# A mixture-of-experts layer on eight cores: the warm-up of TensorE moved behind ScalarE's first activation, with half as many columns again

## The chip, the cores and the metric

One Trainium2 chip, all eight NeuronCores. Each core takes 8 of the 64 sequences and runs the same program on them; the cores exchange nothing. The metric is the device time in microseconds of the slowest core, as the median over executions.

## The reference, cut to what matters

For each of 64 sequences (64 tokens of 256 features) three two-layer networks are evaluated: one of five experts, chosen by the sequence's label, and two shared ones. A gate, computed from the first token, weighs them; the input is added.

```python
def _dense(x, wi_, wo_):
    return jax.nn.relu(x @ wi_) @ wo_
s0 = _dense(x, swi[0], swo[0])
s1 = _dense(x, swi[1], swo[1])
h = jax.nn.relu(jnp.einsum('bsd,bdf->bsf', x, wi[type_label]))
eo = jnp.einsum('bsf,bfd->bsd', h, wo[type_label])
gate_in = jnp.concatenate([eo[:, 0], s0[:, 0], s1[:, 0]], axis=-1)
w = jax.nn.softmax(jax.nn.relu(gate_in @ g1) @ g2, axis=-1)
return x + eo * w[:, 0] + s0 * w[:, 1] + s1 * w[:, 2]
```

Everything is f32. The hidden width is 1024.

## The kernel before, in words

A core holds its 8 sequences as 512 tokens, with the features on the partitions in two chunks (DC = 2), and the hidden features in eight chunks of 128 (FC = 8). Every engine has its order of work written out by hand; semaphores tie them together. TensorE computes the first shared network "A" first, then the experts in four units (two of pairs with one label, "duos", and two of "twins" with labels of their own), then the second shared network "B" and the gate.

Most products are made of split operands. A matrix is split into an upper part, rounded to the fast format fp32r, and the rest: ScalarE writes the upper part (`upper`, line 570), VectorE subtracts it (`lower`, line 678), and TensorE adds three products (hi·hi, hi·lo, lo·hi; `hidden_split`, line 311, and `project_A`, line 330). The first two hidden chunks of A (PLAIN = 2) are not split: they are multiplied in plain f32 straight from the raw data (lines 434 to 444), and the profile shows each plain product as two records.

The opening is what the change and the prediction touch:

- SP issues the loads in this order: x chunk 0, the first piece of swi[0], x chunk 1, the second piece of swi[0], three more pieces of swi[0], two halves of swo[0] (semaphores `x_loaded`, `wiA_loaded`, `woA_loaded`).
- GpSimd writes a tile of ones (line 254, `ones_done`).
- ScalarE loads its function table and does a first activation of one column of the ones (line 587), which sets `warmed`; no engine waits for `warmed` in the kernel before.
- TensorE waits for the ones and does one warm-up product of the ones with a column of them broadcast to 512 columns (line 432), into the bank `hid[3]`, whose content is never read. Then come the plain products (line 439): for each chunk c they wait for x and the weight piece of c.
- After that TensorE runs `hidden_A(2)`, `(3)`, `(4)` (18 products of 512 columns, line 311) and `project_A(0)` (line 330). `hidden_A(2)` needs both halves of x and the third piece of swi[0] split. `project_A(0)` needs the first half of swo[0] split (`lower(A_WO)`) and hidden chunk 0 split.
- ScalarE, in order: `x_hi` (line 590), `upper` of three pieces of swi[0], `relu_A(0)`, `(1)`, `(2)` (line 540), then `upper(A_WO)` once `woA_loaded[0]` is up, and so on. VectorE follows it with `lower` and `low_A` in the same order, after it has sorted the labels.

```python
relu_A(0)
relu_A(1)
relu_A(2)
act.wait_ge(woA_loaded[0], 16)
upper(A_WO)
relu_A(3)
```

Of the kernel before, what the change touches and what calls it, by code (L numbers as in the profile page):

```python
# [14 lines left out]
P = 128  # L15
# [24 lines left out]
GROUP = 32  # L40
GROUPS = P // GROUP
HIDS = 4
WARMUP = 1
FOUR = FC // 2


# [49 lines left out]
def build(nc):  # L96
# [14 lines left out]
    with ctx:  # L111
        def sb(name, shape, dt=F32):
            return ctx.enter_context(nc.sbuf_tensor(name, shape, dt))

        def bank(name):
            return ctx.enter_context(nc.psum_tensor(name, [P, 512], F32))

        def sem(name):
            return ctx.enter_context(nc.semaphore(name))
# [26 lines left out]
        ones = sb("ones", [P, P])  # L146
# [15 lines left out]
        hid = [bank(f"hid{i}") for i in range(HIDS)]  # L162
# [19 lines left out]
        ones_done, warmed = sem("ones_done"), sem("warmed")  # L182
# [116 lines left out]
        def _(pe):  # L299
# [115 lines left out]
            def project_twins(u):  # L415
# [11 lines left out]
                                       skip_group_check=True)  # L427
                mm.then_inc(unit_done, 1)

            pe.wait_ge(ones_done, 1)  # L430
            for _ in range(WARMUP):
                pe.matmul(hid[HIDS - 1][:, :], ones[:, :], ones[:, 0:1].to_broadcast([P, 512]), start=True, stop=True)

            for c in range(DC):
                pe.wait_ge(x_loaded[c], 16)
# [100 lines left out]
        def _(act):  # L536
# [31 lines left out]
            def upper(k):  # L568
                src, hi, _, a, b = PIECES[k]
                act.activation(hi[:, a:b], src[:, a:b], ACT.Copy).then_inc(w_hi_done, 1)  # L570
# [310 lines left out]
```

## Time and profile before

| | us |
|---|---|
| median of 3 runs | 93.32 |
| lowest, highest | 93.2, 103.06 |
| profiled execution | 93.22 |
| span of its slowest core (core 2) | 91.1 |
| spans of its cores, fastest to slowest | 90.5 to 91.1 |
| TensorE busy, of the span | 84.1 (92%) |
| VectorE, ScalarE, GpSimd busy | 40.1, 34.7, 20.7 |

The span runs from the first to the last instruction of a core. Times inside it are in microseconds from its start. A record of a matrix product reaches past the start of the next one, as products are pipelined; the distance from start to start is what one takes of the engine.

### The profile page before, as it was taken

How to read it: one execution, taken by the hardware profiler on the slowest of the kernel's cores; microseconds unless marked ns; L12 is line 12 of the kernel's file. 1: busy time of each engine (PE TensorE's matmuls, PEld its weight loads, DVE VectorE, ACT ScalarE, POOL GpSimd, SP SyncE). 2: the span in 40 equal slices, each digit the busy share in tenths (PEclk: the TensorE clock that was granted, in tenths of full speed). 3: DMA queues.
4: the chain of work that ended last, by engine and by line, in shares of the span. 5: the costliest groups of instructions: out<-in, count | busy, mean ns of one | idle time of the engine just before them, and what ended most of it. 6: DMA issues, size and time to landing. Idle time of an engine off the chain costs nothing.

```text
span 91.1 us, 1378 instructions; the slowest of 8 cores (90.5 to 91.1 us)
## 1 busy us (share of the span) xinstructions
PE 84.1 (92%) x536; PEld 64.6 (71%) x536; DVE 40.1 (44%) x77; ACT 34.7 (38%) x57; POOL 20.7 (23%) x27
## 2 busy tenths in 40 slices
PE   5369999999999999999999999999999999999940
PEld 2034486987366999867999393866688899689930
DVE  0079968977500001820328531258445352108940
ACT  4152866425312224821256351978152420121000
POOL 1002778509754000004801504000300000000000
PEclk9999999999999999999999999999999999999999
DMA  0999999999999999999999999870013400000043
GB/s 16 255 229 291 288 327 345 324 327 367 352 331 324 345 331 363 345 342 306 352 335 338 372 376 372 238 228 13 0 58 89 141 0 0 0 0 7 0 159 71
DMA packets 5462, 20.40 MB, mean 224 GB/s; under 512 B 976, under 2 KB 2384, under 8 KB 3664
## 3 DMA queue, kind: packets, MB, share of 16 engines
q0 software_dynamic: 1920, 13.11, 42.0%
q1 hardware_dynamic: 3120, 6.89, 25.2%
q10 hardware_dynamic: 416, 0.32, 1.2%
q8 instruction: 4, 0.07, 0.3%
q14 instruction: 2, 0.02, 0.0%
HBM read 19.27 MB, written 1.05 MB: 223 GB/s over the span
## 4 chain that ended last, share of the span: by engine, by line
PE 90%; DMA 4%; issue 1%; DVE 1%; SPq 0%
PE hid L311 21%; PE out_bank L330 13%; PE hid L400 8%; PE hid L365 8%; PE job_bank L425 8%; PE out_bank L349 7%; PE hid L439 7%; PE job_bank L380 7%; PE job_bank L349 6%; DMA raw<-swi_in 4%; PE hid L412 2%; PE job_bank L496 1%; PE hid L513 1%; PE hid L485 1%; DVE twin_h L819 1%
## 5 line engine op out<-in xcount | busy, mean ns | idle before, releaser
L661 DVE SCALAR_TENSOR_TENSOR h_lo<-hid,h_hi 128x512 fp32r<-128x512 f32 x18 | 12.3, 690 | 12.3 <-ACT h_hi L540 11.6
L678 DVE TENSOR_TENSOR home_lo<-raw,home_hi 128x1024 fp32r<-128x1024 f32 (+1 forms) x13 | 14.1, 1104 | 6.9 <-ACT home_hi L570 6.6
L540 ACT ACTIVATE h_hi<-hid 128x512 fp32r<-128x512 f32 x18 | 10.7, 596 | 14.5 <-PE hid L311 9.8
L570 ACT ACTIVATE home_hi<-raw 128x1024 fp32r<-128x1024 f32 (+1 forms) x13 | 12.1, 954 | 2.1 <-DMA raw<-swi_in 2.0
L311 PE MATMUL hid<-x_hi,home_hi 128*128 128x512 f32 x28 | 11.7, 418 | 0.0
L311 PE MATMUL hid<-x_lo,home_hi 128*128 128x512 f32 x28 | 11.0, 392 | 0.0
L311 PE MATMUL hid<-x_hi,home_lo 128*128 128x512 f32 x28 | 10.9, 391 | 0.0
L330 PE MATMUL out_bank<-home_hi,h_hi 128*128 128x256 f32 x32 | 9.6, 300 | 0.2 <-issue 0.2
L258 POOL DMA_INDIRECT raw<-wo_in,row_of x6 | 6.2, 1029 | 14.1 <-PE job_bank L425 12.7
L330 PE MATMUL out_bank<-home_hi,h_lo 128*128 128x256 f32 x32 | 9.0, 282 | 0.0
L330 PE MATMUL out_bank<-home_lo,h_hi 128*128 128x256 f32 x32 | 9.0, 282 | 0.0
L296 POOL DMA_INDIRECT e_rows<-unit_out,row_to x4 | 4.7, 1176 | 17.2 <-ACT unit_out L576 16.9
L661 DVE SCALAR_TENSOR_TENSOR duo_lo<-hid,duo_hi 128x512 fp32r<-128x512 f32 x2 | 1.4, 692 | 16.4 <-ACT duo_hi L540 16.4
L258 POOL DMA_INDIRECT raw<-wi_in,row_of x6 | 6.0, 999 | 10.6 <-DVE row_of L729 7.5
L439 PE MATMUL hid<-x_raw,raw 128*128 128x512 f32 x8 | 6.1, 929 | 2.2 <-DMA raw<-swi_in 2.2
L400 PE MATMUL hid<-raw,xs_raw 128*64 128x512 f32 x32 | 7.7, 605 | 0.0
L365 PE MATMUL hid<-xs_raw,raw 128*128 128x128 f32 x64 | 7.7, 276 | 0.0
L365 PEld LDWEIGHTS hid<-xs_raw,raw 128*128 128x128 f32 x64 | 7.4, 192 | 0.4 <-issue 0.4
L330 PEld LDWEIGHTS out_bank<-home_hi,h_hi 128*128 128x128 f32 x32 | 6.1, 190 | 2.2 <-issue 2.2
L425 PE MATMUL job_bank<-raw,h_plain 128*64 128x256 f32 x64 | 7.3, 382 | 0.0
L439 PEld LDWEIGHTS hid<-x_raw,raw 128*128 128x128 f32 x8 | 2.4, 313 | 6.6 <-DMA x_raw<-x_in 3.7
L311 PEld LDWEIGHTS hid<-x_hi,home_hi 128*128 128x128 f32 x28 | 5.3, 188 | 1.4 <-issue 0.6
(103 smaller groups left out, 140.1 us busy)
## 6 DMA issues: line engine op xcount, KB each, us to landing
raw<-swo_in SPq DMA_DIRECT2D x2, 512.0 KB, 8.2
raw<-swi_in SPq DMA_DIRECT2D x1, 1024.0 KB
raw<-swo_in SPq DMA_DIRECT2D x1, 1024.0 KB
raw<-swi_in SPq DMA_DIRECT2D x3, 256.0 KB, 6.3
g_sb<-g_in SPq DMA_DIRECT2D x1, 768.0 KB
x_raw<-x_in SPq DMA_DIRECT2D x2, 256.0 KB, 4.2
xs_raw<-xt_in SPq DMA_DIRECT2D x1, 512.0 KB, 5.4
e_out<-e_rows SPq DMA_DIRECT2D x1, 512.0 KB, 4.0
```

The source lines that it names most:

```text
L258: pool.indirect_dma_start(raw_job[j][i][:, :], None, w, bass.IndirectOffsetOnAxis(row_of[:, j:j + 1], 0)).then_inc(gathered[j][i], 16)
L311: mm = pe.matmul(hid[q % HIDS][:, 0:n], w[:, o:o + P], x[:, c, x0:x0 + n], start=(c == 0 and i == 0), stop=(c == DC - 1 and i == 2))
L330: mm = pe.matmul(A_to[k], h[:, f, k * P:(k + 1) * P], w[:, f * D:(f + 1) * D], start=(f == 0 and i == 0 and k % 2 == 0), stop=(f == FC - 1 ...
L349: mm = pe.matmul(B_to[k], h[:, f, k * P:(k + 1) * P], w[:, f * D:(f + 1) * D], start=(f == 0 and i == 0), stop=(f == FC - 1 and i == 2))
L365: mm = pe.matmul(hid[q % HIDS][:, g * PT:(g + 1) * PT], raw_job[j][0][:, o:o + P], xs_raw[:, c, x0:x0 + PT], start=(g == 0 and c == 0), st ...
L400: mm = pe.matmul(to[i * S:(i + 1) * S], xs_raw[:, c, x0:x0 + S], w[:, half, c], start=(c == 0), stop=(c == DC - 1), skip_group_check=True)
L425: mm = pe.matmul(unit_bank(u)[i * S:(i + 1) * S, 0:D], h_plain[:, f, i * S:(i + 1) * S], raw_job[j][1][:, f * D:(f + 1) * D], start=(f == ...
L439: mm = pe.matmul(hid[f][:, :], raw_A[0][:, o:o + P], x_raw[:, c, :], start=(c == 0), stop=(c == DC - 1), skip_group_check=True)
L540: act.activation(to, frm, how).then_inc(hid_taken, 1)
L570: act.activation(hi[:, a:b], src[:, a:b], ACT.Copy).then_inc(w_hi_done, 1)
L661: dve.scalar_tensor_tensor(out=to, in0=frm, scalar=0.0, in1=upper_part.bitcast(F32), op0=ALU.max, op1=ALU.subtract).then_inc(h_lo_done, 1)
L678: dve.tensor_tensor(lo[:, a:b], src[:, a:b], hi[:, a:b].bitcast(F32), ALU.subtract).then_inc(w_lo_done, 1)
```

## The change

The warm-up waits for `warmed` too, and it is two products, of 512 and of 256 columns, instead of one of 512. Nothing else differs.

```diff
-WARMUP = 1
+WARMUP = (512, 256)
...
             pe.wait_ge(ones_done, 1)
-            for _ in range(WARMUP):
-                pe.matmul(hid[HIDS - 1][:, :], ones[:, :], ones[:, 0:1].to_broadcast([P, 512]), start=True, stop=True)
+            pe.wait_ge(warmed, 1)
+            for n in WARMUP:
+                pe.matmul(hid[HIDS - 1][:, 0:n], ones[:, :], ones[:, 0:1].to_broadcast([P, n]), start=True, stop=True)
```

## Rows read from the trace of the kernel before

**Rows 1.** Spans and mean granted TensorE clock of the cores.
```profile
core 0: 90.5 us, clock 0.998
core 1: 90.9 us, clock 0.991
...
core 5: 91.1 us, clock 1.000
```

**Rows 2.** The chain that ended last, by engine, core 2.
```profile
PE 90%; DMA 4%; issue 1%; DVE 1%; SPq 0%
```

**Rows 3.** Core 2 in order of time: start, length, engine, line, operation, count, idle before.
```profile
1.00 2.07 PE L432 MATMUL hid<-ones 128*128 128x512 f32 x2 [1.00 <-POOL ones L254]
2.50 0.20 ACT L587 ACTIVATE warm<-ones 128x1 f32<-128x1 f32 x1
...
4.56 6.67 PE L439 MATMUL hid<-x_raw,raw 128*128 128x512 f32 x8 [1.49 <-DMA raw<-swi_in]
...
7.86 0.58 PEld L439 LDWEIGHTS hid<-x_raw,raw 128*128 128x128 f32 x2 [1.13 <-DMA x_raw<-x_in]
...
9.81 0.34 PEld L439 LDWEIGHTS hid<-x_raw,raw 128*128 128x128 f32 x1 [0.52 <-issue]
10.64 0.19 PEld L311 LDWEIGHTS hid<-x_hi,home_hi 128*128 128x128 f32 x1 [0.49 <-issue]
```

**Rows 4.** Core 2 by stretches: stretch, us, PE busy, granted clock, DMA share, GB/s.
```profile
7.00:8.00 1.00, 1.00 (x2) 1.00 0.91 333
```

**Rows 5.** Core 1, TensorE in order of time: first plain product and a later one.
```profile
4.48 1.19 PE L439 MATMUL hid<-x_raw,raw 128*128 128x512 f32 x1 [1.41 <-DMA raw<-swi_in]
...
7.17 0.69 PE L439 MATMUL hid<-x_raw,raw 128*128 128x512 f32 x1
```

**Rows 6.** Core 5, TensorE in order of time: the first and the last two plain records.
```profile
4.96 1.19 PE L439 MATMUL hid<-x_raw,raw 128*128 128x512 f32 x1 [1.88 <-DMA raw<-swi_in]
...
10.21 1.04 PE L439 MATMUL hid<-x_raw,raw 128*128 128x512 f32 x1
...
11.06 0.62 PE L439 MATMUL hid<-x_raw,raw 128*128 128x512 f32 x1
```

**Rows 7.** First plain record on core 7 and on core 3, the earliest and the latest.
```profile
4.22 1.19 PE L439 MATMUL hid<-x_raw,raw 128*128 128x512 f32 x1 [1.15 <-DMA raw<-swi_in]
...
5.25 1.19 PE L439 MATMUL hid<-x_raw,raw 128*128 128x512 f32 x1 [2.18 <-DMA raw<-swi_in]
```

**Rows 8.** Chain of core 1 in order of time: twelve products of 512 columns, of 256 columns.
```profile
17.16 2.75 PE hid L311 x12
19.91 1.43 PE out_bank L330 x12
```

**Rows 9.** Core 0 in order of time: ScalarE's relus and `upper(A_WO)`, TensorE's `project_A(0)`.
```profile
11.14 1.55 ACT L540 ACTIVATE h_hi<-hid 128x512 fp32r<-128x512 f32 x3
12.57 1.07 ACT L570 ACTIVATE home_hi<-raw 128x1024 fp32r<-128x1024 f32 x1
...
14.95 0.38 PE L330 MATMUL out_bank<-home_hi,h_hi 128*128 128x256 f32 x1 [0.64 <-DVE home_lo L678]
```

**Rows 10.** Core 1 in order of time: the same.
```profile
11.24 1.56 ACT L540 ACTIVATE h_hi<-hid 128x512 fp32r<-128x512 f32 x3
13.09 1.06 ACT L570 ACTIVATE home_hi<-raw 128x1024 fp32r<-128x1024 f32 x1 [0.29 <-issue]
...
15.47 0.39 PE L330 MATMUL out_bank<-home_hi,h_hi 128*128 128x256 f32 x1 [0.85 <-issue]
```

**Rows 11.** Core 5 in order of time: `relu_A(2)` and `upper(A_WO)`.
```profile
13.09 0.60 ACT L540 ACTIVATE h_hi<-hid 128x512 fp32r<-128x512 f32 x1 [0.77 <-PE hid L311]
13.59 1.05 ACT L570 ACTIVATE home_hi<-raw 128x1024 fp32r<-128x1024 f32 x1
```

**Rows 12.** The chain's last long piece on core 0, then on core 1.
```profile
81.01 5.86 PE job_bank L349 x48
...
81.53 5.86 PE job_bank L349 x48
```

## The prediction, made before the changed kernel was run

> **What bounds the kernel now.** I read the spans of the cores first, then the chain of waits, then the opening 16 us of several cores in order of time.
>
> The metric is the slowest of eight cores, and the spans lie within 0.6 us [rows 1]: 90.5 on core 0, 90.9 on core 1, 91.1 on core 5, as on core 2. The profiled execution took 93.22 us, so 2.1 us lie around the slowest span; the median of the runs shown, 93.32, is 0.1 above it, and I add 2.1 to a span to get a time. The chain is TensorE for 90% and DMA for 4% [rows 2]; the DMA piece is the first data, for which TensorE sits idle 1.49 us ahead of the plain products of line 439 [rows 3]. So the kernel is a TensorE stream, and what can change is its opening.
>
> In the opening [rows 3] the reader is to see four things on core 2. The warm-up starts at 1.00, as soon as the ones are written, and is over by about 3.1. TensorE then sits until 4.56, when the first x and weights are in. ScalarE's first activation, the one that sets `warmed`, is done at 2.50 + 0.20 = 2.70. And the weight loads go from 0.34 us at 9.81 to 0.19 at 10.64. On core 5 the records of line 439, two to a product, stand 0.85 us apart, 10.21 to 11.06, and the second is shorter by 0.42, half of that [rows 6]: the clock went from its 1.2 to its 2.4 GHz level there, and on core 2 too it did so only about six microseconds after the data came. The granted clock column is 1.00 even at 7 to 8 us [rows 4], so early on I read the level from the steps.
>
> When it rises differs by core. On core 1 the data work starts at 4.48 and the record that starts at 7.17 is already short, 0.69 instead of 1.06 us, so the rise lies near 7.4, 2.9 us in [rows 5]. On core 5 the work starts at 4.96 and the record of 11.06 is the first short one, so the rise lies near 11.1, 6.1 us in [rows 6]. These are the ends of the eight cores.
>
> **The change, part by part.** *The wait on `warmed`* moves the warm-up from 1.00 to 2.70 + 0.05 = 2.75 (0.05 is my estimate of a semaphore's step). Behind it on TensorE are only the warm-up and the plain products, whose data come between 4.2 (core 7) and 5.3 (core 3) [rows 7], so the wait itself delays nothing. ScalarE does not change.
>
> *The matmuls.* The one of 512 columns occupies 1.01 + 0.85 = 1.86 us: its two records last 2.07 in all [rows 3], the second with a tail of 0.21 that the next one would cover (a record of 1.06 every 0.85). One of 256 columns in plain f32 is not in the trace. Its bounds are nothing (if it hid entirely) and 1.7 us (as if it were 512 wide, two steps of 0.85). Where both widths occur, twelve take 2.75 us at 512 and 1.43 at 256 [rows 8], so I take half, 0.85. TensorE is then taken from 2.75 to 2.75 + 1.86 + 0.85 = 5.46 (4.6 to 6.3 at the bounds). No data come after 5.3, so there is no hole, but on core 2 the plain products start at 5.46 instead of 4.56 + 0.13 (the extra length of a first record) = 4.69: 0.77 us later. The bank that is written, hid[3], is next used by `hidden_A(3)`, behind `hidden_A(2)`, which begins at 10.64 [rows 3]: no wait.
>
> *The rise.* Unbroken work now begins at 2.75 instead of 4.2 to 5.3. If the rise comes as long after it as on these cores, 2.9 to 6.1 us, it falls at 5.65 to 8.85 instead of 7.4 to 11.1.
>
> *The plain products' end.* Eight records of 0.85 from 5.46 would end at 12.26 at 1.2 GHz; each microsecond at 2.4 GHz counts double, so with a rise at r they end at (12.26 + r) / 2. The same sum gives (11.89 + 11.1) / 2 = 11.5 on core 5 now, where the last one starts at 11.06 and, halved, takes 0.43 (11.89 is 4.96 + 0.13 + 6.8). With the latest rise, 8.85, it gives 10.55; an early rise ends earlier, but the second half of x and weights does not land before some 7.9 on core 2 (the weight load of line 439 waits until 7.86 [rows 3]), so never under 9.6. That is 0.9 us gained for the core that is now latest.
>
> *What is late next.* `project_A(0)` needs the first half of swo split: ScalarE's `upper(A_WO)` and VectorE's `lower(A_WO)`. On core 0 `upper` starts at 12.57 and line 330 at 14.95, 2.38 later [rows 9]; core 1 has 13.09 and 15.47 [rows 10]. `upper(A_WO)` starts after the last of three conditions. (a) TensorE: on core 5 `relu_A(2)` could only start at 13.09, 1.6 after the plain products' end, and `upper` followed at 13.59 [rows 11]: line 330 comes at end + 1.6 + 0.5 + 2.38 = end + 4.5, now 15.97. (b) ScalarE's own queue: on core 0 the three relus ran back to back from 11.14, and `upper` followed at 12.57; TensorE was ahead, idle 0.64 us before line 330 [rows 9]. (c) The transfer of swo: on core 1 the relus were done by 12.8, and `upper` stood 0.29 us more; the profile says "issue", but the code has only `woA_loaded[0]` there, so I take it for the transfer [rows 10].
>
> After the change (a) gives at most 10.55 + 4.5 = 15.05. By (b) and (c) nothing changes: 14.95 stays on core 0 and 15.47 on core 1. From line 330 on the stream is rigid: core 0 reaches its last long piece at 81.01 and core 1 at 81.53, 66.06 after line 330 on both [rows 9, 10, 12]; so 0.5 us ahead meets no new wait, and this gain is kept to the end. The span is line 330 plus 75.1 (core 5) to 75.6 (core 0).
>
> The sum: cores 2, 3 and 5, now bound by TensorE, fall to about 15.05 + 75.5 = 90.6 or their own (b) and (c); core 1 stays at 90.9 and becomes the slowest. 90.9 + 2.1 = 93.0 us, 0.2 below the profiled execution and 0.3 below the median. Of 0.9 us gained on TensorE's opening some 0.2 to 0.3 reaches the metric.
>
> A rule that speaks against any gain is in the Trainium skill, "TensorE: Matmul & The Clock Gate", section "What's actually happening": the ramp costs less than 1% of a typical span. By the rule the whole ramp is under 0.9 us and no change of it could bring the time below 92.3. The trace disagrees with it here: on core 2 some six microseconds of work at half rate are 3 us, 3.3% of the span. By the row alone there would be more to win than by the rule; the sum above goes by neither, as conditions (b) and (c) cut it sooner.
>
> **The rivals.** *Nothing to measure (93.3).* The transfer of swo sets the end whatever TensorE does. For it: on core 1 it already does, with TensorE idle 0.85 us ahead of line 330, and the slowest of eight fresh draws may well be later than 13.09. Against: on core 0 it was in before 12.57. Landing 0.3 later than on core 1 gives 15.8 + 75.5 = 91.3, 93.4 with the 2.1; the present slowest span gives 93.2.
>
> *More (92.6).* The transfers of all cores land as on core 0: line 330 at about 15.0, span 90.5, time 92.6. For it: core 0 does so. Against: eight cores would have to, and the slowest counts.
>
> *Slower (93.7).* The rise does not follow the warm-up: the overrun into the data is paid and nothing comes back. For it: on cores 2 and 5 the clock took some six microseconds of data work, although a warm-up had run. Against: that warm-up ended 1.5 us before the data, and core 1 rose after 2.9. The place is the plain products, with a start at 5.46. With a rise still at 11.1 they end at (12.26 + 11.1) / 2 = 11.68, line 330 at 16.2, the span at 91.3 to 91.7: time 93.4 to 93.8, as one core of eight is enough. It decides from the point where end + 4.5 passes 15.6 (a span of 91.1): a rise later than about 9.9, over 7.1 us after the warm-up starts. The upper bound of the narrow matmul, 0.85 more, would add 0.4 to that.
>
> **How the numbers follow.** I give the forecast (93.0) 0.5, nothing to measure 0.2, more 0.15, slower 0.12, anything else 0.03. A range of 92.5 to 93.6 leaves out the far part of "slower" and the rest. A measurement tells about 2% from no change, here 1.9 us: none of the cases reaches that on either side. A gain of 1.9 would need line 330 near 13.7, below what (b) allows on any core shown; a loss of 1.9 would need a rise past 12. So faster 0.01, within 2% 0.97, slower 0.02.
>
> **What would show it.** Right: line 432 from about 2.75 to 5.5 with no idle time ahead of line 439; the first short weight load by 5.6 to 8.9 on every core; the three relus back to back on all cores, with `upper(A_WO)` at 12.2 to 13.1; line 330 between 14.6 and 15.5; no new TensorE wait after it. Wrong: weight loads of 0.34 us after 9, line 330 past 15.6 with ScalarE waiting for TensorE, or a stall after line 330. If line 330 comes before 14.5, condition (b) or (c) was read wrongly.

## The result: 103.09 us, 10% slower, though the opening went much as forecast

| | before | after |
|---|---|---|
| median | 93.29 (4 runs) | 103.09 (4 runs) |
| lowest, highest | 93.2, 103.06 | 102.84, 103.32 |
| profiled execution, slowest span | 93.22, 91.1 | 103.24, 101.2 |
| ratio, with its 95% interval | | 1.106 [1.101, 1.112] |

The comparison leaves the one execution of before at 103.06 out. Four executions of each are few, and the experiments show that on other occasions the kernel before takes 103 us in nearly every run; that it did so in only one of four here is part of the 10%. The forecast of 93.0, within 92.5 to 93.6, was wrong, and so were 0.97 for "within 2%" and 0.02 for "slower".

The view to read first is again the spans of the cores with their mean granted clock; it answers to [rows 1].

```profile
core 0: 101.0 us, clock 0.824
core 1: 101.2 us, clock 0.828
...
die 0 (median of its cores): 100.8 us, clock 0.830
die 1 (median of its cores): 100.6 us, clock 0.834
```

All eight cores are 9.0 to 10.5 us longer, and the mean granted clock is 0.83 where it was 0.99 to 1.00. The 40 slices of the profile page say when:

```profile
PEclk9999888888888888888888888888888888888887
```

A slice is 2.5 us. The granted clock is at 0.9 or more for four slices and lower from the fifth to the end. Finer stretches of core 4 place the fall. The columns are the stretch, its us, the busy time of PE, PEld, DVE, ACT and POOL with the number of instructions in brackets, the granted clock, the DMA share and GB/s:

```profile
10.00:11.00 1.00, 0.72 (x3) 0.65 (x4) 0.79 (x3) 0.72 (x2) 0.69 (x2) 1.00 1.09 254
11.00:12.00 1.00, 1.00 (x5) 0.82 (x5) 1.00 (x2) 0.88 (x2) 0.69 (x2) 0.83 0.91 315
12.00:13.00 1.00, 1.00 (x6) 0.82 (x5) 1.00 (x3) 0.95 (x2) 0.79 (x1) 0.81 1.16 397
...
50.00:60.00 10.00, 10.00 (x67) 8.14 (x66) 4.79 (x5) 4.86 (x7) 1.01 (x1) 0.81 0.98 291
```

It falls to 0.81 at 11.1 us and stays there. On cores 2 to 7 it does so between 10.87 and 11.75; cores 0 and 1 are at 0.81 from the moment they leave the 1.2 GHz level, at about 7.8 and 8.9. The steps say the same. Core 1 in the chain that ended last, in order of time:

```profile
2.50 0.21 ACT warm L589
2.71 0.14 issue
2.85 2.90 PE hid L434 x4
5.75 5.48 PE hid L441 x8
11.23 4.73 PE hid L311 x18
15.96 1.63 PE out_bank L330 x12
17.59 3.15 PE hid L311 x12
20.74 1.61 PE out_bank L330 x12
```

Twelve products of 512 columns take 3.15 us where they took 2.75 [rows 8], a ratio of 1.145, though 1 / 0.81 is 1.23. At the lower clock a product takes 3.15 / 12 = 0.2625 us, which is one column a cycle (512 at 0.81 of 2.4 GHz are 0.263); at the full clock it takes 0.229, which is more than the 0.213 of 512 such cycles. Those 0.016 us beyond the columns are gone at the lower clock, so the product grows by less than 1.23; what they are, no run shows. The chain ends on core 1 with the last long piece of line 349:

```profile
91.99 6.54 PE job_bank L349 x48
```

From line 330 (15.79) to it are 76.2 us, where they were 66.06 [rows 9, 10, 12]. That is 10.1 us of the 10.3 between the two spans of core 1, 90.9 and 101.2. The rest nearly cancels: line 330 comes 0.3 later, the last long piece is 0.7 longer, and what follows it is 0.8 shorter.

The opening went much as forecast. TensorE on core 1 in order of time, with the relu and the `upper` behind it:

```profile
2.85 2.90 PE L434 MATMUL hid<-ones 128*128 128x512 f32 x4 [2.85 <-ACT warm L589]
5.54 5.69 PE L441 MATMUL hid<-x_raw,raw 128*128 128x512 f32 x8
...
12.85 0.60 ACT L542 ACTIVATE h_hi<-hid 128x512 fp32r<-128x512 f32 x1 [0.65 <-PE hid L311]
...
13.34 1.05 ACT L572 ACTIVATE home_hi<-raw 128x1024 fp32r<-128x1024 f32 x1
```

The warm-up runs from 2.85 to 5.54 and there is no idle time ahead of line 441, where [rows 3] has 1.49 us. The rise comes at 6.48 (core 7) to 8.87 (core 1). Core 7's weight loads, the last long one and the first short one:

```profile
6.39 0.24 PEld L441 LDWEIGHTS hid<-x_raw,raw 128*128 128x128 f32 x1 [0.52 <-issue]
6.87 0.19 PEld L441 LDWEIGHTS hid<-x_raw,raw 128*128 128x128 f32 x1 [0.24 <-issue]
```

Where the clock did not fall, three cores of four have a span near the predicted one. In the four runs of the changed kernel 14 of 16 pairs of cores had a clock of 0.82 to 0.84. The other two: cores 2 and 3 in one run, at 0.99 and 1.00, with spans of 90.5 and 90.4; cores 4 and 5 in another, at 1.00 and 0.98, with 90.5 and 94.6. So the question is not what the edit costs on its path, but whether it brings the lower clock, and by which part.

### The profile page after: what moved, and what is told of

The parts are those of the page before. It is cut to its first block, busy times and chain, and to the rows that moved or that the text cites. A ratio compares the mean times of both kernels' runs of the same rounds, so it can differ in the third digit from the quotient of the medians.

```text
span 101.2 us, 1383 instructions; the slowest of 8 cores (100.1 to 101.2 us)
## 1 busy us (share of the span) xinstructions
PE 95.6 (95%) x538; PEld 73.9 (73%) x538; DVE 40.1 (40%) x77; ACT 34.7 (34%) x57; POOL 19.6 (19%) x27
## 4 chain that ended last, share of the span: by engine, by line
PE 95%; ACT 1%; DVE 0%; ACTq 0%; issue 0%
PE hid L311 22%; PE out_bank L330 13%; PE hid L400 9%; PE hid L365 9%; PE job_bank L425 9%; PE out_bank L349 7%; PE job_bank L380 7%; PE job_bank L349 6%; PE hid L441 5%; PE hid L434 3%; PE hid L412 2%; ACT L589 1%; PE job_bank L498 1%; PE hid L515 1%; PE hid L487 1%; DVE twin_h L821 0%
## 5 line engine op out<-in xcount | busy, mean ns | idle before, releaser
L542 ACT ACTIVATE h_hi<-hid 128x512 fp32r<-128x512 f32 x18 | 10.6, 597 | 16.9 <-PE hid L311 13.5
L311 PE MATMUL hid<-x_hi,home_hi 128*128 128x512 f32 x28 | 12.9, 462 | 0.0
L311 PE MATMUL hid<-x_lo,home_hi 128*128 128x512 f32 x28 | 12.1, 433 | 0.0
L311 PE MATMUL hid<-x_hi,home_lo 128*128 128x512 f32 x28 | 12.1, 433 | 0.0
L330 PE MATMUL out_bank<-home_hi,h_hi 128*128 128x256 f32 x32 | 10.3, 321 | 0.0
L400 PE MATMUL hid<-raw,xs_raw 128*64 128x512 f32 x32 | 9.3, 711 | 0.0
L365 PE MATMUL hid<-xs_raw,raw 128*128 128x128 f32 x64 | 9.2, 309 | 0.0
L365 PEld LDWEIGHTS hid<-xs_raw,raw 128*128 128x128 f32 x64 | 8.8, 223 | 0.5 <-issue 0.5
L425 PE MATMUL job_bank<-raw,h_plain 128*64 128x256 f32 x64 | 8.9, 439 | 0.0
L330 PEld LDWEIGHTS out_bank<-home_hi,h_hi 128*128 128x128 f32 x32 | 7.0, 219 | 2.2 <-issue 2.0
L425 PEld LDWEIGHTS job_bank<-raw,h_plain 128*64 128x64 f32 x64 | 5.1, 156 | 3.3 <-issue 0.4
L330 PEld LDWEIGHTS out_bank<-home_hi,h_lo 128*128 128x128 f32 x32 | 7.1, 221 | 0.0
```

What stands on the lines that cost most here:

```text
L311: mm = pe.matmul(hid[q % HIDS][:, 0:n], w[:, o:o + P], x[:, c, x0:x0 + n], start=(c == 0 and i == 0), stop=(c == DC - 1 and i == 2))
L330: mm = pe.matmul(A_to[k], h[:, f, k * P:(k + 1) * P], w[:, f * D:(f + 1) * D], start=(f == 0 and i == 0 and k % 2 == 0), stop=(f == FC - 1 ...
L365: mm = pe.matmul(hid[q % HIDS][:, g * PT:(g + 1) * PT], raw_job[j][0][:, o:o + P], xs_raw[:, c, x0:x0 + PT], start=(g == 0 and c == 0), st ...
L400: mm = pe.matmul(to[i * S:(i + 1) * S], xs_raw[:, c, x0:x0 + S], w[:, half, c], start=(c == 0), stop=(c == DC - 1), skip_group_check=True)
L425: mm = pe.matmul(unit_bank(u)[i * S:(i + 1) * S, 0:D], h_plain[:, f, i * S:(i + 1) * S], raw_job[j][1][:, f * D:(f + 1) * D], start=(f == ...
L542: act.activation(to, frm, how).then_inc(hid_taken, 1)
```

## The experiments

**How to read them.** By the mean clocks of the runs the cores 0-1, 2-3, 4-5 and 6-7 go together; in the profiles, apart from cores 0 and 1 above, the two of a pair fall within about 0.3 us of each other, while the pairs of one execution can lie 6 us apart, and all these falls come between 9.8 and 16.5 us into the span. But for four pairs with mean clocks between (0.89 to 0.96), a pair falls then or not at all; the kernel with a stop in the middle, whose mean clock is lowered by the stop, is left out of this. A fallen core's span is mostly 100 to 102 us, an unfallen one's 89 to 93, and since the slowest core counts, one fallen pair of four is enough. So I counted, over all runs of a kernel, the pairs with a mean clock under 0.9. Occasions differ a lot, and each was on a chip of its own but for the last two, so a kernel stands only against the kernel before beside it on the same occasion: 88 of 116 pairs (76%) on the first chip, 120 of 140 (86%) on the second, 16 of 68 (24%) on the third, 54 of 92 (59%) and 40 of 64 (62%) on the fourth, which came twice.

| chip | kernel | pairs fallen | runs with none | median, us | idle |
|---|---|---|---|---|---|
| first | before | 88 of 116 (76%) | 0 of 29 | 103.17 | 0.1 |
| | wait only | 44 of 48 (92%) | 0 of 12 | 103.01 | 0.6 |
| | long, no wait | 9 of 24 (38%) | 1 of 6 | 102.83 | 1.3 |
| | zeros in the warm-up | 47 of 48 (98%) | 0 of 12 | 103.39 | 0.3 |
| | hole and common start | 43 of 48 (90%) | 1 of 12 | 103.71 | 0.0 |
| second | before | 120 of 140 (86%) | 0 of 35 | 103.25 | 0.1 |
| | the change | 46 of 48 (96%) | 0 of 12 | 103.25 | 0.2 |
| | long, data held to 5.25 | 45 of 48 (94%) | 0 of 12 | 103.4 | 0.3 |
| | 1,280 columns from the start | 34 of 52 (65%) | 0 of 13 | 102.99 | 0.9 |
| | no warm-up | 52 of 56 (93%) | 0 of 14 | 103.3 | 0.3 |
| third | before | 16 of 68 (24%) | 6 of 17 | 102.58 | 0.1 |
| | the change, split x zero | 21 of 32 (66%) | 0 of 8 | 103.18 | 0.2 |
| | stop in the middle | 1 of 24 (4%) | 5 of 6 | 109.92 | 0.7 |
| | long, no wait | 3 of 24 (12%) | 4 of 6 | 94.3 | 1.4 |
| | 1,024 columns, no wait | 5 of 52 (10%) | 9 of 13 | 93.92 | 1.0 |
| fourth | before | 54 of 92 (59%) | 0 of 23 | 103.08 | 0.1 |
| | the change | 44 of 48 (92%) | 0 of 12 | 103.19 | 0.2 |
| | late and short | 30 of 56 (54%) | 0 of 14 | 102.95 | 0.3 |
| | 1,408 columns from the start | 14 of 24 (58%) | 0 of 6 | 103.21 | 0.9 |
| | 1,024 columns, no wait | 10 of 32 (31%) | 1 of 8 | 102.56 | 1.5 |
| fourth again | before | 40 of 64 (62%) | 0 of 16 | 103.08 | 0.1 |
| | 1,024, data held to 5.25 | 40 of 56 (71%) | 0 of 14 | 103.12 | 0.6 |
| | 1,024, data free | 2 of 24 (8%) | 4 of 6 | 92.9 | 1.5 |

"Idle" is TensorE's idle time between 6 and 10.5 us, the mean over the eight cores of the profiled execution (4.5 less its busy time by stretches; for before, of the one profile that there is). More on it at the end. The pairs of one run are not independent, and the count of a run is at most four.

**The first chip: which part of the change does it?** The wait alone:

```diff
-WARMUP = (512, 256)
+WARMUP = (512,)
```

> The warm-up waits for `warmed` as in the change, but is one product of 512 columns as before: TensorE is busy from 2.84 to about 4.7, then waits for the data where they land later. In the changed kernel every core but none starts its plain products at 5.53, without a pause, and the granted clock settles at 0.81 on all cores. Theory H (no pause between warm-up and data brings the clock down): most cores have a pause of 0 to 0.6 us, so some cores or runs fall and some don't, 92.5 to 103. Theory L (all cores start their data work at the same instant): the starts spread over 4.7 to 5.3, fewer cores fall, nearer 93. Theory C (the 768 columns of warm-up instead of 512 draw it down by themselves): 512 as before, so no fall, 92.5 to 93.3, clock 0.99 to 1.00.

The longer warm-up alone, at once:

```diff
-            pe.wait_ge(warmed, 1)
```

> The 768 columns of warm-up without the wait: busy from 1.00 to 3.7, then a pause of 0.5 to 1.6 us until the data. Theory C (the columns): the clock falls to 0.81 on all cores, about 103. Theories H and L: the pause and the spread of the starts are those of before, so 93, clock 0.99 to 1.00.

The change with zeros for ones:

```diff
-            pool.memset(ones[:, :], 1.0)
+            pool.memset(ones[:, :], 0.0)
```

> The changed kernel with a tile of zeros instead of ones, so that the warm-up multiplies zeros; the times of all instructions stay. The output does not depend on the tile. Theory C, read as current drawn by the warm-up itself: the clock stays at 1.00 and the time falls to about 92.8. Theories H and L (the place in time of the real work): no difference to the changed kernel, 103, clock 0.83.

And the kernel before with its data work held on every core to one moment by four activations of 512 columns, so that the hole stays but the cores start together:

```diff
+            for i in range(4):
+                act.activation(e_out..., ones[:, 0:1].to_broadcast([P, 512]), ACT.Copy).then_inc(paced, 1)
+                act.wait_ge(paced, i + 1)
...
+            pe.wait_ge(paced, 4)
```

> The kernel before with its warm-up from 1.00 to 2.9, but the plain products wait for four activations of ScalarE that end at about 5.5 on every core: a pause of 2.6 us, and then all cores start their data work together, as in the changed kernel. Theory L (the common start): the clock falls to 0.81 on most cores, about 103. Theory H (no pause): it stays at 1.00; the opening is later by 0.5 to 1.0 us, so 93.5 to 94.5.

Measured: 92, 38, 98 and 90% of the pairs fell, with 76% of before beside them. Before itself had no run here without a fallen pair, so the ratios say nothing (0.997 [0.994, 1.000] for the wait alone). The change with ones was not run on this chip; with zeros in the tile it falls in 98%, so the draw of the warm-up's own products (theory C) is out. The wait with the old 512 columns does nearly the same; the longer warm-up alone does the contrary, though its columns are the change's own. L had expected scattered starts and fewer falls for the wait alone, but the profile has six cores starting their data work at 4.68 to 4.73 and two at 5.08 and 5.09, so this run does not speak against L. The kernel with a hole falls as well, so a missing hole (H) is not needed. What stood was L (the cores begin the data work together) and R (an early rise spares).

**The second chip: common start or early rise?** The change again; the long warm-up without the wait, but with the data held to 5.25 by the same four activations; the warm-up so long that it reaches the data from the start, `WARMUP = (512, 512, 256)` without the wait; and the kernel before without a warm-up, `WARMUP = 0`.

> The changed kernel as it is, beside the kernel before on the same chip, to count in how many pairs of cores (0-1, 2-3, 4-5, 6-7) the granted clock falls to 0.81: so far 14 of 16 pairs with the change and, on another occasion, 88 of 116 without. If the change raises the chance of a fall, some 90 to 100% of the pairs here and clearly more than in the kernel before beside it; if it was the occasion alone, the same share in both.

> The 768 columns of warm-up from 1.00 to 3.7, of which 9 of 24 pairs fell, and then the plain products of all cores together at 5.25. Theory L (the common start of the data work brings the clock down): back to some 90% of the pairs, about 103.5. Theory R (what counts is that the clock rises early, before or at the start of the data work): as without the common start, 30 to 50% of the pairs.

> A warm-up of 1280 columns from 1.00 to about 5.4, without a pause into the data and with the common start of the changed kernel, but the clock should rise at 4 to 7, most cores ahead of the data. Theory L: some 90% of the pairs fall. Theory R: fewer than the 9 of 24 of the shorter one.

> No warm-up at all: the data work starts where the data land, 4.2 to 5.3, from rest. Theory L: as in the kernel before, 76% of the pairs or fewer. Theory R (a longer warm-up that is over early protects): more than in the kernel before, 80 to 100%.

Measured: 96, 94, 65 and 93%, against 86%. The change's own median here is 103.25 as before's is, a ratio of 1.001 [0.998, 1.004]: where before falls in every run, the 10% is not to be seen. Held to 5.25 the long warm-up loses what it had gained. Run into the data from the start it falls less often, with no hole, so again it is not the hole. Without a warm-up the clock rises last (7.2 to 13.5), the cores start scattered (4.21 to 4.82), and 93% fall, which L did not expect.

Two profiles speak against R, pair by pair. With the data held to 5.25, the clock of cores 6 and 7 is up when the data work starts (two weight loads in 0.30 us, where two long ones take 0.50), and yet this pair is the first to fall. Core 6, a weight load and a stretch, then two stretches of core 0 (columns as above), which rises only near 10 us and falls last:

```profile
5.26 0.30 PEld L441 LDWEIGHTS hid<-x_raw,raw 128*128 128x128 f32 x2 [2.05 <-ACT e_out L591]
10.00:11.00 1.00, 1.00 (x4) 0.83 (x5) 0.58 (x2) 0.69 (x2) 0.91 (x1) 0.82 0.94 324
...
12.00:15.00 3.00, 3.00 (x15) 2.48 (x14) 2.34 (x4) 2.19 (x4) 2.39 (x3) 1.00 0.99 332
17.00:20.00 3.00, 3.00 (x15) 2.60 (x15) 2.14 (x12) 0.75 (x2) 0.00 (x0) 0.81 0.98 361
```

And without a warm-up the one pair that keeps its clock is 4-5, whose core 5 rises last of all:

```profile
13.12 0.33 PEld L311 LDWEIGHTS hid<-x_hi,home_lo 128*128 128x128 f32 x1
13.52 0.19 PEld L311 LDWEIGHTS hid<-x_hi,home_hi 128*128 128x128 f32 x1
...
core 5: 92.1 us, clock 0.999
```

**The third chip: is it the products behind, or any restart?** The change with the split parts of x set to zeros; the long warm-up with a stop of TensorE in the middle of the dense work; the long warm-up again, and one of 1,024 columns.

```diff
-                act.activation(x_hi[:, c], x_raw[:, c], ACT.Copy).then_inc(x_hi_done, 1)
+                act.activation(x_hi[:, c], x_raw[:, c], ACT.Copy, scale=0.0).then_inc(x_hi_done, 1)
...
-                dve.tensor_tensor(x_lo[:, c], x_raw[:, c], x_hi[:, c].bitcast(F32), ALU.subtract)...
+                dve.tensor_tensor(x_lo[:, c], x_hi[:, c].bitcast(F32), x_hi[:, c].bitcast(F32), ALU.subtract)...
```

> The changed kernel with the split parts of x written as zeros (scale 0 in ScalarE's copy, x_hi minus x_hi on VectorE), so that all split hidden products of A and B, and most of the projections of A and B, multiply zeros; the instructions, their order and their waits stay, the two plain chunks and the four expert units still work on data. Theory P (the fall is set off by what the products draw in the first split stage, 10 to 16 us, where it has always come): few pairs fall, under 30%, time 92.5 to 93.5. Theory S (it is set off by the order of starts and pauses before, whatever is multiplied): 90% or more, 103.

The stop: the load of `fold` moves from SP to ScalarE, behind `copy_unit(TWINS1)`, twice in a row, and TensorE waits for both:

```diff
             project_twins(TWINS1)
+            pe.wait_ge(fold_loaded, 32)
             hidden_duo(DUO1, 1)
```

> The warm-up of 768 columns from 1.00, which left most pairs at full clock, and one more pause: behind the twins' projection, at about 41 us, TensorE waits for two small transfers in a row, some 4 to 6 us, and goes on with dense work. Theory S (a restart from rest into dense work brings the clock down): pairs that were still at full clock fall there, and end at a mean clock of 0.90 to 0.95; few stay at 1.00. Theory P (what draws most is the stage of 10 to 16 us, with all engines busy): no fall there, every pair has either a mean clock of about 0.84 or of 1.00 less the pause. Time 97 to 99 without a fall, 103 to 108 with.

> The warm-up of 768 columns from 1.00 without the wait once more, beside its longer and shorter relatives on one chip: if its 9 of 24 pairs were no chance, again clearly fewer pairs fall than in the kernel before beside it (76 to 86% so far), 30 to 65%.

The last one is the long warm-up with `WARMUP = (512, 512)`:

> A warm-up of 1024 columns from 1.00 to 4.6: a pause of 0 to 0.7 us, and starts of the data work that mostly follow the data. If the early and long warm-up protects: as few pairs as with 768 columns or fewer, 30 to 60%. If the common start brings the falls back: between that and the 34 of 52 of the warm-up that runs into the data.

Measured: 66, 4, 12 and 10%, against 24%. With one side of the split products of A at zero two pairs of three still fall, where P (those products' draw decides) had under 30%. The change with its real x was not run on this chip, so whether the zeros lowered the share at all stays open. The stop is worth a look, by stretches on core 2 (columns as above):

```profile
36.00:40.00 4.00, 4.00 (x38) 3.00 (x39) 2.36 (x2) 2.16 (x4) 0.00 (x0) 1.00 1.02 334
42.00:56.00 14.00, 0.00 (x0) 0.00 (x0) 0.00 (x0) 0.00 (x0) 2.18 (x3) 0.56 0.93 319
58.00:60.00 2.00, 2.00 (x11) 2.00 (x11) 0.00 (x0) 0.00 (x0) 0.00 (x0) 0.50 0.77 247
61.00:63.00 2.00, 2.00 (x20) 2.00 (x19) 0.69 (x1) 0.76 (x2) 0.00 (x0) 1.00 0.00 0
64.00:80.00 16.00, 16.00 (x110) 11.48 (x110) 7.33 (x9) 9.29 (x15) 2.29 (x2) 1.00 0.16 51
```

and its waits on TensorE (in total, times, longest):

```profile
PE hid L364 <- DMA fold<-fold_in: 16.1, 1, 16.1
```

TensorE rests 16.1 us on this core (13.5 to 16.1 on the eight), the clock goes to its 1.2 GHz level, comes back at about 61, and the dense work goes on at 1.00 to the end. That any restart of dense work on all cores brings the fall (S) is therefore out. The cores restart between 54.75 and 57.09, not together; and where the one fallen pair of 24 fell is not on record, as its run was not profiled. The DMA queues are nearly empty behind this stop (0.16 of their time, 0.91 to 1.16 after the opening of the changed kernel), so a restart beside full queues was not tried. The long warm-ups had few falls a second time, on another chip, and there the medians show it: 94.3 and 93.92 with 102.58 for before.

**The fourth chip: idle time, or the place of the warm-up?** The change a third time; the wait with a short warm-up, `WARMUP = (256,)`, which leaves TensorE idle as long as the change does and yet lets the data start when they come; 1,408 columns from the start without the wait, `WARMUP = (512, 512, 384)`; and 1,024 again.

> The changed kernel once more, on a chip that may differ, beside the three below and the kernel before: the reference for the share of pairs that fall. In the runs so far every kernel whose warm-up waited for `warmed`, or whose data work began together, had more falls than the kernel before beside it. Expected: clearly more pairs than in the kernel before.

> The wait on `warmed` stays, the warm-up is 256 columns only: busy from 2.84 to 3.8, then a pause, and the data work starts where the data land (4.2 to 5.3), not together. Theory L (the common start): no more pairs than in the kernel before. Theory I (TensorE's idle time before the data work; here 2.84 us at the start and 0.4 to 1.5 us more, against 1.0 and 1.3 to 2.4 before): more pairs than in the kernel before, as many as with the change.

> 1408 columns of warm-up from 1.00 without the wait, into the data: all cores start their data work together at about 5.8, later than with the change, but TensorE idles for only 1.0 us before. Theory L: as many pairs as with the change or more. Theory I: fewer pairs than in the kernel before.

> 1024 columns from 1.00 to 4.6 without the wait, the kernel with the fewest falls so far together with that of 768 columns (5 of 52 pairs, against 16 of 68 before): fewer pairs than the kernel before again under theory I, idle 1.0 us and 0 to 0.7 us; under theory L about as many as before, as part of the cores start together. The runs without a fall 92.5 to 93.1.

Measured: 92, 54, 58 and 31%, against 59%; the change's ratio is again 1.001 [0.998, 1.004]. Idle time ahead of the data (I) is out: the late and short one falls like before. So the wait on `warmed` does not raise the share by itself; with 256 columns behind it nothing changes. The 1,408 columns from the start fall like before, where L expected as many as with the change and I fewer; but in the profile its cores start their data work at 5.14 to 5.85 and not together as had been expected, so it is no clean test of L. The late and short one also shows best that pairs fall and not dies; the spans and clocks of its profiled execution:

```profile
core 0: 100.4 us, clock 0.838
core 1: 100.6 us, clock 0.836
core 2: 90.5 us, clock 1.000
core 3: 90.3 us, clock 0.992
core 4: 91.1 us, clock 1.000
core 5: 91.4 us, clock 1.000
core 6: 100.5 us, clock 0.839
core 7: 100.4 us, clock 0.840
```

One pair of each die is at 0.84, the other at 1.00 over the same work.

**The fourth chip again: one wait.** Both kernels have the four activations on ScalarE and 1,024 columns from the start; they differ in one line.

```diff
             for n in WARMUP:
                 pe.matmul(...)
-            pe.wait_ge(paced, 4)
```

> 1024 columns of warm-up from 1.00 to 4.6, four activations of ScalarE that end at about 5.25, and the plain products of all cores wait for the last of them: the early, long warm-up with a common start. It differs from the kernel beside it by that one wait. Theory L (a common start within some 0.05 us brings pairs down): as many pairs as with the change, 85 to 100%, far more than its neighbour. If the common start is not the cause: the same share as its neighbour, 10 to 40%.

> The same kernel, the four activations of ScalarE included, without TensorE's wait for them: the plain products start where the data land or the warm-up ends. Theory L: fewer pairs than in the kernel before beside it, as in the 1024-column kernels so far (5 of 52 against 16 of 68, 10 of 32 against 54 of 92). If the four activations were what raised the share in the kernels with a common start: as many as its neighbour.

Measured: 40 of 56 pairs against 2 of 24. Each of the 14 runs with the data held has two to four fallen pairs, each of the six with the data free none or one. So the four activations on ScalarE are not what brings the falls; TensorE's wait for them is. The share of 71% is less than the 85 to 100% that L expected and far above its neighbour. The median of the second is 92.9: four of its runs had no fall and are 0.899 [0.897, 0.901] of the kernel before beside it, the other two took 102.8. It beats the kernel before there, but only by keeping the clock: a run of before without a fall took 93.2 to 93.3 and 92.66 in the best case, so nothing else is gained that these runs can tell. Core 4's TensorE in order of time, of the kernel with the data held:

```profile
1.00 3.78 PE L433 MATMUL hid<-ones 128*128 128x512 f32 x4 [1.00 <-POOL ones L254]
5.25 4.16 PE L441 MATMUL hid<-x_raw,raw 128*128 128x512 f32 x8 [0.47 <-ACT e_out L591]
10.14 0.50 PE L311 MATMUL hid<-x_hi,home_hi 128*128 128x512 f32 x1 [0.73 <-DVE home_lo L683]
```

and of the one with the data free:

```profile
1.00 3.73 PE L433 MATMUL hid<-ones 128*128 128x512 f32 x4 [1.00 <-POOL ones L254]
4.57 1.88 PE L440 MATMUL hid<-x_raw,raw 128*128 128x512 f32 x4
8.07 1.95 PE L440 MATMUL hid<-x_raw,raw 128*128 128x512 f32 x4 [1.62 <-DMA raw<-swi_in]
10.06 0.47 PE L311 MATMUL hid<-x_hi,home_hi 128*128 128x512 f32 x1
```

The granted clock of the same core by stretches (columns as above), data held:

```profile
10.00:12.00 2.00, 1.86 (x7) 1.63 (x8) 1.52 (x3) 1.55 (x4) 1.39 (x3) 0.84 0.98 322
12.00:16.00 4.00, 4.00 (x20) 3.34 (x20) 3.62 (x6) 3.00 (x6) 3.08 (x4) 0.81 1.01 333
```

and data free:

```profile
10.00:12.00 2.00, 1.96 (x10) 1.62 (x10) 1.10 (x2) 1.13 (x3) 1.51 (x2) 1.00 0.98 339
12.00:16.00 4.00, 3.38 (x17) 2.38 (x16) 4.00 (x7) 3.76 (x6) 3.37 (x3) 1.00 1.03 326
```

The two have the same warm-up. The first starts its data work 0.68 us later, runs it without a pause and falls as the split products begin. The second is done with the first half of the data early, waits 1.62 us for the second half and keeps its clock. The rise differs too: the weight load of the second is short (0.19) at 4.57, while that of the first is long at 5.25 and short at 6.17.

**What is shown and what stays open.** Shown: the loss is the lower granted clock from the opening to the end; it takes pairs of cores; the opening decides how likely it is; and one wait of TensorE ahead of the data moves it from 8 to 71%. For the change itself, its share stands above that of before on both occasions where the two ran side by side (96 against 86%, which is little, and 92 against 59%). Of its two parts, the 768 columns without the wait lie at 38 and 12%, under before, and the wait with 512 or 768 columns behind it at 92 to 98%, where before had 59 to 86%; with 256 columns behind it there is no difference to before. By these counts, taken on several occasions, what raises the share is the wait together with the columns that follow it.

Not settled is what in the opening decides. L is not the whole: the last kernel's cores start within 0.2 us of each other (4.55 to 4.74) and fall least. R does not decide it by itself, by the two pairs above and by the kernel before, whose profile rises at 7.4 to 11.1 and keeps its clock on all cores; but in the last two kernels it goes along with the count, as by 5.3 the clock is up on six of the eight cores with the data free and on two with the data held. What goes best with the counts is the last column of the table. The five rows with a mean idle time of 1.0 us or more between 6 and 10.5 us lie at 8 to 38%, each 11 to 54 points under its neighbour of before; the two at 0.9 lie 0 and 20 points under; and of the others all but the stop in the middle (19 under) and the late and short one (5 under) lie 7 to 42 points above. This was read afterwards, from one profile of each kernel, and no kernel put such a pause into the changed one, so it is a correlation and no cause. One profile also places a kernel roughly only: the stop in the middle has the opening of the long warm-up without the wait, and shows 0.7 where the other two show 1.3 and 1.4. And pair by pair it does not hold: in the profile of before cores 2 to 5 have no idle time there and keep their clock, and with the data held the pair with the least (cores 0 and 1, 0.5 and 0.3 us) is the one that keeps it. Why the same kernel before falls in 24% of its pairs on one occasion and in 86% on another is open too; chip and hour changed together.

## Why the prediction was wrong, step by step

*The wait, the matmuls, the hole*: much as worked out, 2.85 to 5.54 for 2.75 to 5.46. The step from ScalarE to TensorE, estimated at 0.05, took 0.15 (2.70 to 2.85); the narrow product took the half of a wide one that was chosen.

*The rise*: 6.48 to 8.87, where 5.65 to 8.85 was forecast and 7.4 to 11.1 was read before.

*The plain products' end and what is late next*: line 311 starts at 9.8 to 10.6 where an end of at most 10.55 was worked out. On core 3 `upper(A_WO)` is at 12.14 and line 330 at 14.59. The three relus, which were to run back to back on all cores, do not there: ScalarE waits 0.60 us for TensorE ahead of the third, so condition (a) still sets that core. On core 1 line 330 is at 15.79, beyond the 15.5 of the forecast, with ScalarE waiting 0.65 us for TensorE: the sum (12.26 + r) / 2 counted each microsecond behind the rise double, and this core came out of 1.2 GHz into 0.81.

*From line 330 on the stream is rigid, 66.06 us*: **this is the step that failed.** It was read on two cores [rows 9, 10, 12] and carried over as if it belonged to the kernel. It belonged to a granted clock of 1.00. At 0.81 the same stretch takes 76.2 us, with no new wait and no other order: the only TensorE wait that the list of core 1 has is the one on `warmed`. So "this gain is kept to the end" failed too: the opening decided the clock of the stream, a path from the change to the metric that the sum did not have.

*The times of before*: the table ahead of the prediction has an execution of 103.06, 9.8 above the next. That execution was never explained. It is the time that all four runs of the changed kernel have; its clocks are not on record, but each of the later runs of before that took over 102 us had fallen pairs.

*The rivals*: "slower" looked for a late rise and stopped at 93.8. Its sum for a loss of 1.9 us was off as well: by (12.26 + r) / 2 that needs a rise near 14, not 12. A fall of the clock after the rise was no rival at all. The Trainium skill has it: "TensorE: Matmul & The Clock Gate", section "Seeing it yourself", says that a limiter takes a whole die to 13/16 of its clock, within about 5 to 20 us of a third core of the die starting dense products, and holds it while the load lasts. The runs agree on the 0.81 and that it holds to the end, and roughly on the time: most profiled falls lie 4.3 to 11.3 us behind the start of a core's data work, those of cores 0 and 1 of the changed kernel 2.3 and 3.4 us behind it. They differ on the rest: pairs of cores fall, two of the four in the late and short kernel, and with all eight cores busy to the end four runs of the last kernel kept 0.99 to 1.00 throughout. The page also has that all-ones and all-zero operands do not trip it. With zeros for ones in the warm-up 98% of the pairs fell, and with x at zero in the split products 66%, so here other operands were enough.

From rows alone such a rival was to be had: one execution of before in three at 103.06, so a time of about 103 with a chance that the opening may move.

Had the clock stayed, the sum might have held: three of the four unfallen cores of the changed kernel have 90.4 to 90.5 us, against 90.9 forecast for the slowest. But the unfallen cores of before have 90.5 to 91.1, so this is no test of a gain of 0.2. The fourth, 94.6 at a mean clock of 0.98, is not explained. A core with 0.98 in another profile (the long warm-up without the wait, core 1, 92.0 us) waited 2.65 us for its second piece of weights and ran the next 3 us at the 1.2 GHz level again; whether this one did so is not on record.

## What to carry to other kernels

On eight cores, read the granted clock of every core in every run before a time is believed: a kernel with two times 10% apart is to be judged by how often it gets each, and a change of the opening can move that share while it gains what it should on its own path. An execution far from the others in the times of the kernel before is a row to explain ahead of the prediction. Here the warm-ups of 768 and 1,024 columns that start as soon as their operand is there and let the first data work run freely kept the clock most often; a wait for ScalarE, between them and the data or ahead of 512 or 768 columns, lost it.

## What the runs showed of the hardware

The lower level is granted by pairs of cores, in the profiles from 9.8 to 16.5 us on (sooner on two cores), to the end of the dense work; but for a few, a pair that passes the opening at 1.00 keeps it for the rest of its 90 us. At 0.81 the products of 512 columns are 1.145 times as long, not 1.23. On four chips the same kernel before got it in 24, 59 to 62, 76 and 86% of the pairs. And a stop of 13.5 to 16.1 us in the middle, with a restart from 1.2 GHz into dense work, brought it to at most one pair of 24.
